# Two cross-attention layers and a mixture of experts on one core: the zero rows of the dispatch buffer from 98 source partitions in place of 3

**Trace summary.** The page is one execution under the profiler, slowest core; times in us unless marked ns, Lnnn a source line. Parts: engine busy times, 40 slices in busy tenths (PEclk is TensorE's granted clock), DMA queues, the critical chain, the costliest instruction groups (busy, mean ns, idle before and its releaser), DMA issues.

```text
span 5719.0 us, 120295 instructions
## 1 busy us (share of the span) xinstructions
PE 4339.5 (76%) x46609; PEld 3170.1 (55%) x46825; DVE 3730.8 (65%) x6726; ACT 2470.1 (43%) x5046; POOL 3149.2 (55%) x3413
## 2 busy tenths in 40 slices
PE   2368888888888888888888888888887888616993
PEld 1245556666666656566666666565565556314662
DVE  6956777777776777777777777767677776451113
ACT  0334444444444444444444444444444444322330
POOL 1415556565655655565566666555565656363225
PEclk8578989898888999998899899988899998657995
DMA  3253333333333333333333333334333332332223
GB/s 79 84 126 76 76 76 76 75 76 74 73 73 70 74 72 72 75 76 76 76 76 76 76 76 76 76 72 76 76 76 73 76 76 44 66 132 97 67 67 98
DMA packets 398393, 444.65 MB, mean 78 GB/s; under 512 B 102764, under 2 KB 373956, under 8 KB 393732
## 3 DMA queue, kind: packets, MB, share of 16 engines
q1 hardware_dynamic: 387108, 398.74, 33.3%
q10 hardware_dynamic: 3520, 18.48, 1.2%
q0 software_dynamic: 7200, 19.67, 1.0%
HBM read 178.96 MB, written 95.72 MB: 48 GB/s over the span
## 4 chain that ended last, share of the span: by engine, by line
PE 48%; DVE 26%; issue 11%; POOL 10%; ACT 2%; DMA 2%; SPq 1%; DVEq 0%; POOLq 0%; ACTq 0%
DVE mx L1375 9%; PE bank L742 9%; PE bank L720 8%; POOL rest L1224 7%; PE bank L675 6%; PE bank L715 5%; PE bank L694 4%; PE bank L947 3%; PE bank L810 3%; DVE y L1441 3%; PE bank L696 3%; PE bank L759 2%; PE bank L962 2%; DVE k_parts L1403 2%; POOL xd_dram L1290 1%
## 5 line engine op out<-in xcount | busy, mean ns | idle before, releaser
L1224 POOL TENSOR_TENSOR rest<-probs 128x400 bf16<-128x400 f32 x3072 | 2757.4, 917 | 1951.6 <-ACT probs L1008 1947.9
L1375 DVE TENSOR_REDUCE mx<-bank 100x1 f32<-100x482 f32 (+1 forms) x3072 | 1907.1, 651 | 940.9 <-PE bank L742 928.9
L1008 ACT ACTIVATE probs<-bank 128x400 f32<-128x400 f32 x3072 | 1516.8, 503 | 2091.6 <-PE bank L675 2050.7
L742 PE MATMUL bank<-khat,qhat 128*100 128x482 bf16 (+1 forms) x3072 | 1214.0, 421 | 817.9 <-DVE mx L1375 403.0
L694 PE MATMUL bank<-v_mem,probs 128*128 128x33 bf16 (+1 forms) x12288 | 1207.3, 183 | 69.1 <-POOL rest L1224 62.5
L696 PE MATMUL bank<-v_mem,rest 128*128 128x33 bf16 (+1 forms) x12288 | 1177.2, 179 | 0.0
L675 PE MATMUL bank<-qhat,khat 128*128 128x200 bf16 x6144 | 1126.4, 268 | 29.4 <-DMA qhat<-m_parts 19.7
L694 PEld LDWEIGHTS bank<-v_mem,probs 128*128 128x128 bf16 (+1 forms) x12288 | 971.1, 99 | 249.2 <-POOL rest L1224 126.8
L742 PEld LDWEIGHTS bank<-khat,qhat 128*100 128x100 bf16 x3072 | 362.0, 128 | 997.1 <-DVE mx L1375 564.1
L696 PEld LDWEIGHTS bank<-v_mem,rest 128*128 128x128 bf16 (+1 forms) x12288 | 875.6, 100 | 64.4 <-issue 0.5
L675 PEld LDWEIGHTS bank<-qhat,khat 128*128 128x128 bf16 x6144 | 586.2, 107 | 308.6 <-issue 74.2
(11 more groups left out here) (245 smaller groups left out, 4103.9 us busy)
## 6 DMA issues: line engine op xcount, KB each, us to landing
khat<-k_parts SPq DMA_DIRECT2D x1152, 128.0 KB, 6.4
c_dram<-c_parts SPq DMA_DIRECT2D x32, 1536.0 KB, 6.3
c_parts<-c_dram SPq DMA_DIRECT2D x96, 512.0 KB, 4.2
ctx_t<-in_ctxT SPq DMA_DIRECT2D x32, 1444.0 KB, 6.2
v_mem<-in_mask ACTq DMA_DIRECT2D x32, 564.1 KB
arena<-in_w SPq DMA_DIRECT2D x24, 640.0 KB, 5.5
xd_dram<-zeros SPq DMA_DIRECT2D x32, 393.0 KB
acc<-xd_dram SPq DMA_DIRECT2D x49, 256.0 KB, 2.8
```

The lines of the kernel that those rows point to most:

```text
L742: te.matmul(o, qhat[l][:, j, s, :], khat[l][:, j, c * MC:c * MC + n], start=not masked, stop=True).then_inc(m_mm[l], 1)
L1008: nc.scalar.activation(probs[:, g % 4, 0:4 * S], sc_bank[g % 2][:, 0:4 * S], ACT.Exp).then_inc(exp_done[l], 1)
L1224: po.tensor_tensor(rest[:, g % 4, 0:4 * S], probs[:, g % 4, 0:4 * S], hi, ALU.subtract).then_inc(res_done[l], 1)
L1375: ve.tensor_reduce(mx3[:, h, s * 4 + jj, c:c + 1], mx_bank[u % 2][0:S, 0:min(MC, T - c * MC)], AX.X, ALU.max).then_inc(m_red[l], 1)
```

**Starting point.**

- median of 3 runs: 5707.07 us (5700.09 to 5714.35)
- the profiled execution: 5720.73 us, span 5719.0 us
- granted TensorE clock, mean: 0.863
- PE busy: 4339.5 us (76%)
- DVE busy: 3730.8 us (65%)
- POOL busy: 3149.2 us (55%)
- ACT busy: 2470.1 us (43%)
- DMA queue of SyncE (q1): 387108 packets, 398.74 MB, 33.3% of 16 engines' span
- zero copy, xd_dram<-zeros: 32 issues, 393.0 KB each
- khat<-k_parts: 1152 issues, 128.0 KB each

**Computes.**

```python
x = x + _L0_xattn_ref(_layernorm(x), ctx_2048, ...)             # x (32, 100, 256), ctx (32, 1444, 256), 16 heads of 16
x = x + _L0_ffn_ref(_layernorm(x), lut, gate_idx, up_idx, down_idx)   # w = lut[idx], 256 -> 688 -> 256
x = x + _L1_xattn_ref(_layernorm(x), ctx_2048, mask, ...)       # q and o projections on values rounded to 8 bits
x = x + _L1_ffn_ref(_layernorm(x), Wr, br, w1, b1, w2, b2, ...)
# _L1_ffn_ref, the mixture of experts (E = 12, K = 3, 256 -> 640 -> 256):
probs = jax.nn.softmax(x @ Wr + br, axis=-1)
top_vals, top_idx = jax.lax.top_k(probs, K)
ew = jax.nn.softmax(top_vals, axis=-1)
for e in range(E):
    mask = (top_idx == e).any(axis=-1)
    w_e = sum(where(top_idx == e, ew, 0.0)) / max(count, 1)
    h = relu(x @ w1[e] + b1[e]) @ w2[e] + b2[e]
    out = out + mask[..., None] * (w_e * h)
pooled = out.mean(axis=1)
phi = sigmoid(relu(pooled @ Wp1 + bp1) @ Wp2 + bp2)
return out * (1.0 - (phi > 0.7) * 0.8)
```

**Patch.** A second buffer of zeros, zero_row, has 98 partitions of 512 bf16 (1 KB) and is the source of the zero copy. Each partition is written to 4 consecutive rows of xd_dram, in place of 131 consecutive rows from each of 3 partitions. The rows per batch go from 393 to 392 (32 x 392 = 12544, the slots that the tiles cover). GpSimd sets the new buffer to zero in the prologue. zeros3 stays as the source of the small qhat copies.

```diff
@@ -47,7 +47,7 @@
 CT = (TOPK * B * S + (TW - 1) * E) // TW
-ZERO_ROWS = 3 * (-(-CT * TW // (3 * B)))
+ZERO_ROWS = CT * TW // B
 SLOT_ROWS = ZERO_ROWS * B
@@ -203,6 +203,7 @@
     zeros3 = sb(p1, "zeros3", [3, NP, S], BF16)
+    zero_row = sb(p1, "zero_row", [ZERO_ROWS // 4, 2 * D], BF16)
@@ -510,9 +511,9 @@
         def zero_rows(b):
 
-            rows = xd_dram.rearrange("(b p r) d -> b p r d", b=B, p=3)[b]
-            zero = zeros3[:, :, :].rearrange("p j q -> p (j q)")[:, 0:2 * D].rearrange("p (u c) -> p u c", u=1)
-            sp.dma_start(rows, zero.to_broadcast([3, ZERO_ROWS // 3, 2 * D])).then_inc(out_sem, 16)
+            rows = xd_dram.rearrange("(b p r) d -> b p r d", b=B, r=4)[b]
+            zero = zero_row[:, :].rearrange("p (u c) -> p u c", u=1)
+            sp.dma_start(rows, zero.to_broadcast([ZERO_ROWS // 4, 4, 2 * D])).then_inc(out_sem, 16)
@@ -1214,6 +1215,7 @@
         po.memset(zeros3[:, :, :], 0.0).then_inc(const_ready, 1)
+        po.memset(zero_row[:, :], 0.0).then_inc(const_ready, 1)
@@ -1778,7 +1780,7 @@
-N_CONST = 12
+N_CONST = 13
```

**Effect.** The kernel now needs 6.6% less time.

| | before | after |
|---|---|---|
| median | 5703.58 us (4 runs, 5687.59 to 5714.35) | 5324.43 us (4 runs, 5308.13 to 5341.29) |
| ratio | | 0.9338, 95% interval 0.9297 to 0.9379 |
| span of the profiled execution | 5719.0 us | 5339.5 us |
| mean granted clock | 0.863 | 0.887 |
| first phase ends (loads of x_mem issued) | 4979.74 us | 4601.40 us |

The account below looks back on a forecast made before the run. TensorE was taken to bound the stage until it stalls for qhat and khat transfers delayed by the zero copy. 5707 - 341 gave about 5360 us, 8 times in 10 between 5285 and 5460.

Parts of the forecast that it names:

- the transfers behind the copy set the end: SyncE's queue, each batch: qhat, c_dram and khat transfers issued behind the zero copy come late, and TensorE's first L742 needs them.
- khat begins about 12 us earlier: SyncE's queue: three q_parts issues take about 1.9 us in place of 12.0, so c_dram and khat start some 12 us earlier.
- 0 to 3 us of the stall are left: TensorE before the first L742 of layer 0: full DMA stretch ends near 2515, leaving 0 to 3 of 12.3 us.
- 11 us in each of 31 batches, 341 us: TensorE's wait before the first L742 of layer 0: 11 us saved, 31 times, 341 us.
- the copy is slow because it runs on 3 DMA engines: Zero copy: DMA engines busy 0.18, 3 of 16, as many as source partitions; 98 partitions should use all or nearly all.
- The share of 0.18: DMA engines' busy share during the old zero copy, read as 3 of 16 engines, as many as the source has partitions.
- the spread copy is 3.5 us of all engines: Zero copy from 98 partitions, on all or nearly all engines: 0.18 x 19.7 = 3.5 us of work.
- The clock: TensorE's clock, 0.63 in the stall and 1.00 ahead of it, may give a little more if it rises slowly; no size.
- waits on DVE might come instead: TensorE, once the stall shrinks, may meet other waits sooner, of DVE above all; no size given.

**Why the prediction was right, and where its reason was wrong.**

The forecast was 5360 us (5285 to 5460), 341 us or 6.0% gained; measured were 5324.4 us, 6.6% gained (ratio 0.9338, 0.9297 to 0.9379).

**The main cause.** The copy of zeros read its rows out of partitions 0, 1 and 2, and from there DMA got only 25 GB/s: 17 us and more for 393 KB. SyncE's next issues, the transfers of the queries (qhat), stood stuck behind it (11.99 us for three of them), so that those of the keys (khat) began 12.7 us late, and TensorE waited 7.7 to 12.8 us for them in 30 batches, 315 us of 398.5 in all. From 98 partitions the copy is over in about 3 us, the same issues take 2.08 us, and the wait is 81.0 us in all. With the old copy and only its place in the queue changed, into a gap of 24 us, the kernel took 5302.6 us against 5692.7, and with no copy in the batches at all 5313.0 us: the position behind which others queue is what cost, and the cost is now gone.

**That the transfers behind the copy set the end: right.** The two kernels above, with the old copy elsewhere and with none, both take 132.3 to 132.5 us a batch, as the changed one does within 0.4 us, against 145.4 before.

**That khat begins about 12 us earlier and 0 to 3 us of the stall are left: right.** The start moved from 19.7 to 7.0 us behind the first qhat issue, and of the pauses only one of 4.6 us is left over 4 us in the batches between 400 and 4450 us. But the saving a batch was too high: 11 us in each of 31 batches, 341 us, had been reckoned from one batch with a pause of 12.3 us, and the 30 pauses were 10.5 us on average. All waits of this kind shrank by 317.5 us.

**That the copy is slow because it runs on 3 DMA engines, one for each source partition: wrong.** This was the step that priced the gain, and it gave the right size for another reason. A kernel that read one partition kept a share of 0.73 of all engines busy and still moved 26 to 27 GB/s and took 5697.6 us, no faster than before. A kernel with 3 engines on partitions 0, 4 and 8 moved 55 GB/s or more and took 5333.2 us, while the kernel with the same copy from the neighbours 0, 1 and 2 of the same buffer took 5701.7 us; the two differ in nothing else. What bounds the copy is something at the source that neighbouring partitions share. The share of 0.18 was the sign that misled: a share of 0.73 moved no more than one of 0.17, so it counts engines that hold a packet, not what they move. The Trainium skill, page SBUF — State Buffer, section Door 1: The DMA port swizzle, states that 4 neighbouring partitions share one of 16 ports with 27.2 GB/s each; the traces agree, with 25 GB/s for 3 neighbours, 26 to 27 for one partition, and at least 55 for three partitions that are four apart.

**That the spread copy is 3.5 us of all engines: too high.** It was the old share times the old time, 0.18 x 19.7, and so held the engines' waiting too. The last copy of the changed kernel shows 0.59 x 3.0 = 1.8 us, with a transfer of 100 KB beside it, and a kernel with no copy in its batches took 132.3 us a batch against 132.7.

**The clock: left open as "a little more", in fact about 55 us.** The matmuls right behind the old stall ran at a granted clock of 0.87, after 0.63 in it. With the stall gone, the same 4608 value matmuls take 666.0 us in place of 701.1 and the same 3072 maxima 1197.5 in place of 1214.0, 52 us of the 61 that the first phase gained beyond the waits. Over all 43602 matmuls of that phase, against the kernel that copied from three neighbours of the new buffer, it is 55.0 us, while the granted clock rose from 0.88 to 0.91.

**The sum: near by two misses that offset each other in part.** Waits were saved for 317.5 us and not 341, and the 55 us of the clock were not in the sum. With the waits alone the gain would have been 24 us under the 341 that were forecast; with the clock it was 379.

**That waits on DVE might come instead: they did not.** TensorE's wait for the maxima's reductions is 403.1 us against 403.0.

**What to carry to other kernels.**

Look at a transfer by what is queued behind it: when the issues behind one copy take 12 us where they usually take 2, the copy is the culprit though nobody waits for it by name, and moving it into a gap of the queue can do as much as making it fast (5302.6 and 5324.4 us here). When a copy out of SBUF is slow, read its GB/s beside its DMA share: here many engines busy at 25 GB/s meant that the source was too narrow, and the same data from three partitions that lie four apart went more than twice as fast on as many engines. A constant that is broadcast by DMA was cheap to hold in 98 partitions (1 KB in each, one memset of 0.51 us); one partition or three neighbours as its source made it a queue blocker.

**What the chip showed that was not expected.**

- One partition and three neighbouring ones give the same 25 to 27 GB/s, with 3 engines or with a share of 0.73; three partitions four apart gave 55 GB/s or more. That the group is exactly four partitions was not tried.
- The engine count does not follow the number of source partitions: one partition with 392 rows was carried at a share of 0.73, the pattern of 98 partitions at up to 0.85. The Trainium skill, page DMA: Bandwidth & Descriptors, section Why a DMA increments its semaphore by 16 and not by 1, gives 14 engines for both 392 and 98; 14 of 16 is 0.875, and the traces agree as far as a share can show it.
- SyncE is held at the issue, not only the data behind it: right behind the last old copy the issue of a transfer of 100 KB took 5.26 us, behind the new one 0.48 us. How much is held is not set by the copy's length alone: behind the copy from one partition, as slow as the old one, that issue took 0.47 us, and in a batch it was the second issue behind the copy that was held, for 13 us. Why is not shown.
